# Shared products from step 65, merged token tiles of the last batch, and matmuls of ones ahead of pieces

**Profiler page.** One profiled execution on the slowest core, in us unless ns is written; L12 is line 12 of the kernel. 1 busy time (PEld: TensorE's weight loads), 2 busy tenths in 40 slices (PEclk: granted clock), 3 DMA queues, 4 the chain that ended last, 5 costly groups with the idle time before them and its releaser, 6 DMA issues.

```text
span 279.5 us, 5530 instructions
## 1 busy us (share of the span) xinstructions
PE 220.4 (79%) x1709; PEld 181.4 (65%) x1709; DVE 195.5 (70%) x566; ACT 123.4 (44%) x288; POOL 74.2 (27%) x90
## 2 busy tenths in 40 slices
PE   5788785959977997679779477987799999999600
PEld 2452454837856796567647346977699999999500
DVE  6564876775867889767785747777768777775366
ACT  4335622332653364536457335257235555565200
POOL 6021020011101111050101600282712444544472
PEclk9799999797999999999988865699999999999955
DMA  6999933773496004610803650110233343421093
GB/s 195 350 328 328 237 94 102 232 242 133 157 234 186 0 5 127 207 62 25 234 0 111 179 159 2 52 57 21 77 95 99 95 129 107 132 62 37 8 326 116
DMA packets 29973, 37.33 MB, mean 134 GB/s; under 512 B 4068, under 2 KB 24805, under 8 KB 29946
## 3 DMA queue, kind: packets, MB, share of 16 engines
q1 hardware_dynamic: 24234, 28.89, 35.5%
q0 software_dynamic: 1872, 4.23, 4.3%
q10 hardware_dynamic: 3840, 3.86, 4.3%
HBM read 16.60 MB, written 14.86 MB: 113 GB/s over the span
## 4 chain that ended last, share of the span: by engine, by line
PE 48%; DVE 24%; DMA 8%; issue 6%; POOL 5%; SPq 4%; ACT 4%; POOLq 0%; DVEq 0%; ACTq 0%
PE ST L1072 12%; PE A L1072 6%; PE Y L1072 5%; DVE rowmax L874 3%; SPq L434 3%; PE Y L1125 3%; PE TB L1072 3%; PE SQ L1250 3%; DMA rows<-in_wqkv 2%; PE SQ L1111 2%; PE BB L1072 2%; DMA arena_hi<-m_lo 2%; PE ST L1092 2%; POOL rstd L512 2%; PE ST L1041 2%
## 5 line engine op out<-in xcount | busy, mean ns | idle before, releaser
L874 DVE TENSOR_REDUCE rowmax<-SQ 128x2 f32<-128x256 f32 (+1 forms) x64 | 34.4, 551 | 12.8 <-PE SQ L1111 12.5
L599 ACT ACTIVATE PR<-ST 128x384 f32<-128x384 f32 x64 | 31.1, 491 | 24.1 <-PE ST L1092 23.7
L552 POOL DMA_INDIRECT ys<-V,target x23 | 22.4, 975 | 26.6 <-DVE target L1024 22.6
L1111 PE MATMUL SQ<-arena_lo,arena_hi 126*128 126x256 f32 (+1 forms) x128 | 29.1, 314 | 0.0
L515 POOL DMA_INDIRECT xs<-rows,slot x16 | 17.8, 1113 | 40.7 <-DVE slot L841 37.1
L1092 PE MATMUL ST<-arena_hi,arena_lo 128*128 128x256 f32 (+1 forms) x128 | 28.0, 301 | 0.0
L680 ACT ACTIVATE ra<-ST 128x176 f32<-128x176 f32 x39 | 12.4, 317 | 27.8 <-PE ST L1072 27.8
L1107 PE MATMUL SQ<-mask_b,ident_b 128*128 128x256 bf16 x64 | 18.5, 289 | 7.4 <-DVE rowmax L874 4.5
L527 POOL TENSOR_TENSOR ra<-ra,rb 128x256 f32<-128x256 f32 x8 | 7.8, 970 | 60.5 <-DVE rb L919 60.5
L1092 PEld LDWEIGHTS ST<-arena_hi,arena_lo 128*128 128x128 f32 x128 | 20.2, 199 | 1.0
L1041 PE MATMUL ST<-ones_b 128*128 128x256 bf16 x64 | 18.4, 288 | 3.1 <-DMA arena_hi<-m_lo 1.8
(11 more groups left out here) (239 smaller groups left out, 658.8 us busy)
## 6 DMA issues: line engine op xcount, KB each, us to landing
wstage<-in_w SPq DMA_DIRECT2D x14, 352.0 KB
xs<-gb_bc SPq DMA_DIRECT2D x9, 520.0 KB, 9.5
xs<-gb_bc ACTq DMA_DIRECT2D x7, 520.0 KB, 4.3
PR<-xs SPq DMA_DIRECT2D x19, 130.0 KB, 2.1
arena_hi<-qk_hi SPq DMA_DIRECT2D x16, 128.0 KB, 3.1
arena_lo<-qk_hi SPq DMA_DIRECT2D x16, 128.0 KB, 3.0
spread<-mods SPq DMA_DIRECT2D x4, 384.0 KB, 4.0
wstage<-in_wmod SPq DMA_DIRECT2D x1, 1024.0 KB, 7.1
```

Of the source, the lines that this page charges most:

```text
L552: G.indirect_dma_start(out=ys[:, :], out_offset=bass.IndirectOffsetOnAxis(ap=target[:, j % XR:j % XR + 1], axis=0), in_=yrow[:, j % YR, :] ...
L599: nc.scalar.activation(PR[:, n % PSLOTS, :], ST[n % 2][:, 0:3 * P], ACT.Exp, scale=D ** -0.5)\
L874: VE.tensor_reduce(rowmax[:, t, col:col + 2], src, AX.X, ALU.max).then_inc(S["sq_free"], 1)
L1111: last = M(bk[:, e, 0:(t + 1) * P], unit(0, b, c)[0:Q_ROWS, at + t * P:at + (t + 1) * P], unit(1, b, c)[0:Q_ROWS, at:at + (t + 1) * P], st ...
```

**Old kernel.**

| what | before |
|---|---|
| time, median of 3 (lowest to highest) | 281.98 us (281.92 to 282.86) |
| profiled execution, its own time | 281.27 us |
| its span | 279.5 us |
| mean granted TensorE clock | 0.918 |
| PE, DVE, ACT, POOL busy | 79%, 70%, 44%, 27% |
| PE matmuls | 1709 |

**Task.**

```python
h = _layernorm(x) * (1 + ca) + sa            # x: 4 batches x 256 tokens x 256 channels
x = x + ga * attention(h)                    # 16 heads of 16, rope, causal softmax, w_proj
h = _layernorm(x) * (1 + cb) + sb
scores = h @ gate_w.T                        # 8 experts
probs = softmax(scores); top 2 of 8
y = sum over the top 2 of prob * (silu(h @ w1.T) * (h @ w3.T)) @ w2.T     # hidden 176
y = y + (silu(h @ sw1.T) * (h @ sw3.T)) @ sw2.T                           # shared, hidden 352
x = x + gb * y
```

**Change tried.** The shared products begin at step 65 where they began at step 68. In the last batch the pieces of the two token tiles are merged: both tiles are turned in one piece (into banks A and BB), both go through one second turn and one projection. Tables move pieces of the second, third and last batch, and the last group of values goes from step 65 to step 64. Eighteen matmuls of ones stand ahead of seven pieces. Two of the four loads of the experts' second weights come earlier or later by a step or two.

```diff
@@ -71,12 +71,15 @@
            "n_turn1": 24, "proj1": 27, "stats": 28, "norm": 29, "h2_turn": 31, "gate": 33, "g_turn": 34, "route": 34, "tag": 35,
            "rank": 36, "send0": 38, "send1": 38, "send2": 41, "send3": 39}
 
-BACK_SECOND = {**BACK_AT, "rank": 40, "send0": 41, "send1": 42, "send2": 43, "send3": 43}
-BACK_THIRD = {**BACK_AT, "n_turn1": 26, "proj1": 28, "stats": 29, "norm": 30, "h2_turn": 33, "gate": 34, "g_turn": 35,
-              "route": 35, "tag": 36, "rank": 37, "send0": 39, "send1": 39, "send2": 41, "send3": 41}
-BACK_LAST = {"y_out0": 10, "y_out1": 18, "spread": 18, "y_turn0": 19, "n_turn0": 19, "y_turn1": 21, "proj0": 21,
-             "n_turn1": 21, "proj1": 22, "stats": 22, "norm": 23, "h2_turn": 24, "gate": 25, "g_turn": 26,
-             "route": 26, "tag": 27, "rank": 27, "send0": 27, "send1": 29, "send2": 28, "send3": 28}
+BACK_SECOND = {**BACK_AT, "rank": 40, "send0": 41, "send1": 42, "send2": 47, "send3": 47}
+BACK_THIRD = {**BACK_AT, "n_turn1": 26, "proj1": 28, "stats": 29, "norm": 30, "h2_turn": 34, "gate": 36, "g_turn": 37,
+              "route": 39, "tag": 39, "rank": 40, "send0": 40, "send1": 40, "send2": 41, "send3": 41}
+BACK_LAST = {"y_out0": 10, "y_out1": 17, "spread": 17, "yy_turn": 18, "nn_turn": 19, "pproj": 20,
+             "stats": 20, "norm": 21, "h2_turn": 22, "gate": 23, "g_turn": 24,
+             "route": 24, "tag": 25, "rank": 25, "send0": 25, "send1": 25, "send2": 25, "send3": 25}
+BACK_NAMES = ("y_out0", "y_out1", "spread", "y_turn0", "n_turn0", "y_turn1", "proj0", "n_turn1", "proj1", "yy_turn",
+              "nn_turn", "pproj", "stats", "norm", "h2_turn", "gate", "g_turn", "route", "rank", "tag", "send0", "send1",
+              "send2", "send3")
 FIRST = FRONT_FIRST["stats"]
 
 
@@ -86,7 +89,8 @@
 WARM_BLOCKS = 2
 WARM_AT = {("qkv0", 0): 6, ("qk_turn0", 0): 4, ("qk_turn1", 0): 4, ("qkv0", 1): 8, ("qk_turn0", 1): 4,
            ("qk_turn1", 1): 7}
-JOBS = STEPS * B + 4
+WARM_BACK = {("h2_turn", 2): 4, ("yy_turn", 3): 1, ("nn_turn", 3): 3, ("pproj", 3): 2, ("h2_turn", 3): 3, ("gate", 3): 2, ("rank", 3): 3}
+JOBS = STEPS * B + 1
 
 W13_COLS = KC * 2 * HIDDEN
 W13_EARLY = 5
@@ -121,7 +125,7 @@
 PADS = -(-XS_TILES // PAD)
 
 
-W2_AT = (1, 5, 8, 12)
+W2_AT = (1, 3, 9, 11)
 EARLY_CLEAR = 9
 CLEAR_AT = range(0, 2 * (PADS - EARLY_CLEAR), 2)
 
@@ -137,9 +141,9 @@
 
     for stage, tables in (("max", [MAXIMA_AT] * B), ("front", [FRONT_FIRST, FRONT_SECOND] + [FRONT_AT] * (B - 2)),
                           ("back", [BACK_AT, BACK_SECOND, BACK_THIRD, BACK_LAST])):
-        for name in tables[0]:
+        for name in (BACK_NAMES if stage == "back" else tables[0]):
             for b in range(B):
-                if step == STEPS * b + tables[b][name]:
+                if name in tables[b] and step == STEPS * b + tables[b][name]:
                     yield stage, name, b
     for n in range(len(PARTS_W)):
         if part_at(n) == step:
@@ -158,9 +162,9 @@
 
 
 T_TURN = turns("h_turn", "qk_turn0", "qk_turn1", "m_turn0", "m_turn1", "y_turn0", "y_turn1", "n_turn0", "n_turn1",
-               "h2_turn", "g_turn", "rank")
-A_TURN = turns("qkv0", "qkv1", "proj0", "proj1")
-B_TURN = turns("qkv0", "qkv1", "gate")
+               "h2_turn", "g_turn", "rank", "nn_turn")
+A_TURN = turns("qkv0", "qkv1", "proj0", "proj1", "yy_turn", "pproj")
+B_TURN = turns("qkv0", "qkv1", "gate", "yy_turn")
 
 
 def program(nc, x, c_t, wmod, wqkv, wproj, gate, w13, w2, ident, mask, rope, ltri, iota, dest, out):
@@ -225,7 +229,7 @@
         PR = sb("PR", [P, PSLOTS, 3 * P])
         mod4 = PR[0:B, :, :].rearrange("p n q -> p (n q)")[:, 0:4 * C]
         ysb = sb("ysb", [P, 4, T])
-        rden = sb("rden", [P, HEADS])
+        rden = sb("rden", [P, TILES, HEADS])
         yn = sb("yn", [P, C])
         g8 = sb("g8", [EXPERTS, C])
         y_p = two("y", [P, KC, P])
@@ -273,6 +277,8 @@
 
         shared_y = xn[:, 0, :, :]
         hf = rb[:, :]
+        yn_last = [yn, xn[:, 1, 0, :]]
+        y_last = [w[:, 0:KC * T] for w in qk_p]
         padrow = gb_bc[:, :, :].rearrange("p b n -> p (b n)")[:, 0:ROW]
         raw = rows[:, :, :].rearrange("p i n -> p (i n)")
         wqkv_raw = raw[:, 0:KC * 3 * C]
@@ -646,6 +652,10 @@
                             act.wait_ge(S["a_full"], A_TURN["back", f"proj{(i - 1) % 2}", (i - 1) // 2] + 1)
                         nc.scalar.copy(y_p[0][:, :, :], TB[:, 0:C].rearrange("p (k q) -> p k q", k=KC))\
                           .then_inc(S["y_hi"], 1)
+                    if name == "nn_turn":
+                        for c in range(2):
+                            act.wait_ge(stack_sem[(B - 1) % 2][c], 16 * 6 * ((B - 1) // 2 + 1))
+                        nc.scalar.copy(y_last[0], TB[:, :]).then_inc(S["y_hi"], 1)
                     if name == "h2_turn":
                         nc.scalar.copy(h2(0, b), TB[:, :].rearrange("p (k q) -> p k q", k=KC)).then_inc(S["h2_hi"], 1)
                     if name == "gate":
@@ -938,11 +948,11 @@
                         i = TILES * b + int(name[-1])
                         dve.wait_ge(S["t_full"], T_TURN[key] + 1)
                         yv = TB[:, :].rearrange("p (h w) -> p h w", h=HEADS)
-                        link(VE.reciprocal(rden[:, :], yv[:, :, D]))
+                        link(VE.reciprocal(rden[:, 0, :], yv[:, :, D]))
                         if i:
                             dve.wait_ge(S["t_full"], T_TURN["back", f"n_turn{(i - 1) % 2}", (i - 1) // 2] + 1)
                         VE.tensor_tensor(yn[:, :].rearrange("p (h d) -> p h d", h=HEADS), yv[:, :, 0:D],
-                                         rden[:, :].unsqueeze(2).to_broadcast([P, HEADS, D]), ALU.mult)\
+                                         rden[:, 0, :].unsqueeze(2).to_broadcast([P, HEADS, D]), ALU.mult)\
                           .then_inc(S["t_free"], 1)
                     if name in ("n_turn0", "n_turn1"):
                         dve.wait_ge(S["y_hi"], TILES * b + int(name[-1]) + 1)
@@ -960,6 +970,30 @@
                         VE.tensor_tensor(delta[:, :], A[:, 0:C], spread[:, 2, :], ALU.mult).then_inc(S["a_free"], 1)
                         dve.wait_ge(S["a_free"], A_TURN[key] + 1)
                         VE.tensor_tensor(x_sb[:, i, :], x_sb[:, i, :], delta[:, :], ALU.add).then_inc(S["x1_ready"], 1)
+                    if name == "yy_turn":
+                        dve.wait_ge(S["t_full"], T_TURN["back", "n_turn1", B - 2] + 1)
+                        dve.wait_ge(S["rows_ready"], B - 1)
+                        for t, (bk, full, free, turn) in enumerate(((A, "a_full", "a_free", A_TURN),
+                                                                    (BB, "b_full", "b_free", B_TURN))):
+                            dve.wait_ge(S[full], turn[key] + 1)
+                            yv = bk[:, :].rearrange("p (h w) -> p h w", h=HEADS)
+                            link(VE.reciprocal(rden[:, t, :], yv[:, :, D]))
+                            VE.tensor_tensor(yn_last[t][:, :].rearrange("p (h d) -> p h d", h=HEADS), yv[:, :, 0:D],
+                                             rden[:, t, :].unsqueeze(2).to_broadcast([P, HEADS, D]), ALU.mult)\
+                              .then_inc(S[free], 1)
+                    if name == "nn_turn":
+                        dve.wait_ge(S["y_hi"], TILES * b + 1)
+                        low(y_last[1], TB[:, :], y_last[0]).then_inc(S["t_free"], 1)
+                    if name == "pproj":
+                        dve.wait_ge(S["a_full"], A_TURN[key] + 1)
+                        dve.wait_ge(S["spread_ready"], 16 * (b + 1))
+                        dve.wait_ge(S["x1_ready"], TILES * b)
+                        mine, step_x = x_sb[:, TILES * b:TILES * (b + 1), :], xn[:, 1, :, :]
+                        VE.tensor_tensor(step_x, A[:, :].rearrange("p (t n) -> p t n", t=TILES),
+                                         spread[:, 2, :].unsqueeze(1).to_broadcast([P, TILES, C]), ALU.mult)\
+                          .then_inc(S["a_free"], 1)
+                        dve.wait_ge(S["a_free"], A_TURN[key] + 1)
+                        VE.tensor_tensor(mine, mine, step_x, ALU.add).then_inc(S["x1_ready"], TILES)
                     if (stage, name) == ("back", "stats"):
                         dve.wait_ge(S["x1_ready"], TILES * (b + 1))
                         stats(1, b)
@@ -1164,6 +1198,25 @@
                     for g in range(4):
                         last = TR(TB[:, g * P:(g + 1) * P], ysb[:, g, t * P:(t + 1) * P], ident_f[:, :])
                     last.then_inc(S["t_full"], 1)
+                if name == "yy_turn":
+                    pe.wait_ge(S["y_out"], 2 * b + 2)
+                    for t, (bk, full) in enumerate(((A, "a_full"), (BB, "b_full"))):
+                        for g in range(4):
+                            last = TR(bk[:, g * P:(g + 1) * P], ysb[:, g, t * P:(t + 1) * P], ident_f[:, :])
+                        last.then_inc(S[full], 1)
+                if name == "nn_turn":
```

(18 more changed lines are left out.)

**After the run.** Slower: a run takes 0.96% more time than it did.

| | before | after |
|---|---|---|
| median (lowest to highest) | 282.82 us (280.89 to 286.06), 26 runs | 286.61 us (282.79 to 288.51), 26 runs |
| ratio to before | | 1.0096, 95% interval 1.0067 to 1.0125 |
| profiled execution, its own time, its span | 281.27, 279.5 us | 287.36, 285.6 us |
| PE matmuls | 1709 | 1727 |

The account below looks back on a forecast made before the run. The prediction took a chain up to the first expert product as the bound. Last rank products ten us earlier, less a longer send queue, put that product 8.8 us earlier: 281.98 less 8.8 is 273.2 us, range 269.5 to 277.8.

Parts of the forecast that it names:

- What bounds the kernel is a chain that ends in the first expert product: From last score product to first expert product: a chain, not matmul work, bounds; 8.8 us gained there reach the end.
- The shared products start three steps sooner, and that gains.: Ahead of the last rank products: eight shared products instead of seven, three steps sooner; no size of its own.
- The last values are issued before the third batch's rows are needed, and two token tiles are turned in one piece.: Start of the stage and last batch: early values; merged tiles remove one PE, ACT and DVE round; no separate sizes.
- Shared products are about 2 us a step, and nine steps from 158 bring the last rank products to about 181: From last values to last rank products: nine steps with merged pieces, at full-clock shared-product pace, bring these ten us earlier.
- The third batch's slots are known only behind the last batch's routing, so eight scatters run back to back from 181.5 and end near 193.: On POOL behind the last routing: eight sends take 11.4 us, reckoned from four in 5.7 us.
- The fetch comes 2.9 us behind the last scatter, the first expert product 3.7 us behind the fetch.: Behind the sends: fetch near 196, first expert product at 199.6, 8.8 us earlier than before.
- The ones cost at most some 4 us and should hold the clock.: On PE in the changed stage: eighteen products of ones cost at most some 4 us, mostly inside waits, holding the clock.
- The rival of the prediction: At the sends: PE idles, clock falls to 0.50 into expert tiles, extra switches stretch the chain; 284 us; slower 0.03.
- Its two added switches of ScalarE's table: In the rival: two extra switches between Exp and Silu on ACT stretch the chain; no size of their own.

**Why the prediction was wrong: two pieces changed places.**

The main cause of the measured outcome, slower instead of faster, is the order of two pieces inside a step. The change lists the names of the pieces anew, and has the ranking ahead of the tagging (the probabilities of the two chosen experts, which are scattered with each row). In the last batch both fall on the same step, so on VectorE the tag now waits for the ranking and for the computation of the experts' tiles: in the profile after, the slots were ready at 193.12 us and the tag at 196.55, and GpSimd, which issues the scatters of the token rows to their experts, stood 4.60 us with six of the last eight to do. Everything behind follows: the last scatter ended 46.0 us after the last score product instead of 44.2, TensorE waited 2.20 us for the first expert rows, and the first window behind that wait ran at a granted clock of 0.50. With the tag put ahead of the rank again and nothing else altered, the changed kernel took 280.52 us, 0.9895 of the kernel before (0.984 to 0.9949), where it had been 1.0096 (1.0067 to 1.0125). With the tag put behind the rank in the old kernel and nothing else altered, that took 284.45 us, 1.0097 (1.0057 to 1.0136). The effect shows from both sides, 2.0% in the one and 1.0% in the other.

The order of the two pieces turned the sign, but it is not the whole miss. The first expert product was forecast 43.2 us after the last score product and came at 54.8, 11.6 late. With the tag first it came at 49.3, so 5.5 us go with the tag. The 6.1 us left are the last ranking, which came 6.3 us later than forecast even then; what held it is known only in part.

Point by point:

- "What bounds the kernel is a chain that ends in the first expert product, and what that product gains, the end gains." Right in the main. From the first expert product to the end took 71.1 us before, 71.8 after and 71.2 with the tag first; the 0.7 us more after is the low clock at the start.
- "The shared products start three steps sooner, and that gains." (These are the products of the expert that every token passes through.) Right, but masked. With the tag first, starting them at step 68 again took 286.77 us against 280.52.
- "The last values are issued before the third batch's rows are needed, and two token tiles are turned in one piece." The first did what was said: TensorE's idle 3.98 us at the start of the stage became 1.22. What each of the two is worth in the kernel's time had no run of its own.
- "Shared products are about 2 us a step, and nine steps from 158 bring the last rank products to about 181", that is 24.5 us after the last score product. Wrong: 32.5 us after the change, 34.5 before. Even with the tag first it was 30.8, and without the ones besides 30.1. Nine steps of 2 us from 158 would make 176; the other 5 us had no term of their own. From the last values to the last rank products the nine steps took 31.2 us in the profile after, about 3.5 each, and 29.6 with the tag first. Two microseconds is what a step takes where TensorE alone is full (1.88 us a step from 199.6 to 205.3 in the profile before). In the steps between, each piece of the last batch passes through TensorE, ScalarE and VectorE in turn, and each of these also takes a shared product's work, weight casts of 1.05 and 1.22 us and loads of ScalarE's table in its own order. The profile after shows one such place: the last batch's gate was turned at 183.92, but VectorE took it up only at 186.75, behind the third batch's tag and a product that stood behind two table loads. What of all this holds the chain most was not isolated, and the cause of these 6.3 us stays open. It is not the three earlier products: with the tag first and without them, the third batch's rank products, next to last in the chain, came at 27.6 us, against 27.9 with them. Of the 32.5 us in the profile after, 1.6 are the clock: from the third batch's rank products to the last's took 4.50 us at 0.77 to 0.89, and 2.93 at 1.00 with the tag first.
- "The third batch's slots are known only behind the last batch's routing, so eight scatters run back to back from 181.5 and end near 193." The queue of eight was right; its rate was 1.28 us each in a row, where 11.4 us for eight is 1.43. That they run without a stop was the step that failed and turned the sign: they stood 4.60 us behind the second, for the tag. The order of tag and rank stood in the diff and was not priced.
- "The fetch comes 2.9 us behind the last scatter, the first expert product 3.7 us behind the fetch." The first was 2.5 us after the change and 2.6 with the tag first, the second 6.3 and 4.5 us; a shared product and two turns lie between, and they were reckoned too short, all the more at half the clock.
- "The ones cost at most some 4 us and should hold the clock." (Ones are eighteen extra products with no use but to keep TensorE busy.) The second is mostly not what happened. The windows at 160 and at 170 us, granted 0.50 before, were at 1.00 after the change, but they were at 1.00 with the ones taken out too. Of the windows up to 190, taking them out lowered only the one from 165 to 170, to 0.66. And with the ones in place the clock fell all the same, at waits that they don't cover. Taking them out saved 2.3 us by the medians and 0.5% by the ratios with the tag late (1.0045 with an interval of 1.0004 to 1.0087, against 1.0067 to 1.0125), and nothing that can be told from noise (279.70 against 280.52 us) with the tag first.
- The rival of the prediction, a wait for the scatters that lets the clock fall into the expert tiles and ends at 284, is what happened as far as the wait and the clock go; slower was given 3 in 100, and the rival did not name the tag. Its two added switches of ScalarE's table had no run of their own.

The arithmetic closes for the kernel with the tag first: its first expert product came 49.3 us after the last score product where 43.2 was forecast, 6.1 us late, of which the last rank makes 6.3. The late tag adds 3.6 us up to the fetch of the rows, and some 1.9 behind it, to the 54.8 of the changed kernel. These 1.9 us are less certain than the 3.6: with the tag first and the ones taken out, one profiled execution (283.45 us, the longest of four) again had TensorE stand 2.15 us for the rows and run at 0.50 behind them, and its first expert product came at 51.2.

Putting the third batch's pieces back where they were, which looked as if it would relieve the queue, took 291.49 us: the last rank came at 36.4 us, and two of that batch's scatters still stood behind the last batch's first two.

**What to carry to other kernels.**

Where a list of names decides the order inside a step, a new or reordered list is a change to every engine's program: for each pair that changed places, ask what on the critical path waits for the second. In a queue served in order, one entry whose data are late holds back those behind it whose data are ready (here 4.60 us), so ask for each entry when its data come, and not only how long the queue is. And the busy time of the fullest engine is only a lower bound for a step of a pipelined schedule: here 2 us were assumed and 3.3 to 3.5 measured where each piece passes through three engines.

**What the runs showed of the hardware that was not expected.**

A short idle stretch of TensorE did not always have the same effect on its clock. Before the change it stood 2.47 us at 194.6 and the windows from 190 to 210 were granted 1.00:

```profile
197.12 0.42 PE L1250 MATMUL SQ<-ident_f,rb 128*88 128x128 f32 x2 [2.47 <-DVE rb L995]
```

In the old kernel with the tag late it stood 2.40 us at the same place, and the products behind it ran at half speed (products of 352 columns followed each other by 0.29 instead of 0.16 us) for some 6 us. So a wait of about 2.5 us sometimes costs the clock and sometimes not. By an estimate from these figures, 6 us at half speed lose some 3 us, so a difference of that size between two profiles can be this alone. The Trainium skill, "TensorE: Matmul & The Clock Gate", part 1, has the two levels of 1.2 and 2.4 GHz and says that the moment at which the clock comes up varies from run to run. The granted 0.50 and 1.00 agree with the levels; the variation shown here is at a fall of the clock.

A load of ScalarE's table (for another function, such as Exp in place of Silu) took 1.28 us in the stage from 155 us on in every profile, and in the profile after the next operation began 0.01 to 0.02 us behind it:

```profile
182.14 0.36 ACT L663 COPY g<-BB 8x256 f32<-8x256 f32 x1 [1.49 <-PE BB L1106]
182.52 1.28 ACT L667 ACT_TABLE_LOAD   x1
183.81 0.30 ACT L667 ACTIVATE ex<-sco,ntop 128x8 f32<-128x8 f32 x1
```

This is the timeline of ScalarE after the change. The Trainium skill, "ScalarE: Activation LUTs", section "What ACT_TABLE_LOAD costs", gives 1283 ns for the load and another 1380 ns for a drain; the load agrees, and no drain shows here on either side of it, so the measurement decides: 1.28 us a switch.
